# Value columns in pairs with rotating states, and another order of scaling, copying and fetching in the expert stage

**Profile.** One profiled execution on the slowest core, in us unless ns is written; L12 is line 12 of the kernel. 1 busy time (PEld: TensorE's weight loads), 2 busy tenths in 40 slices (PEclk: granted clock), 3 DMA queues, 4 the chain that ended last, 5 costly groups with the idle time before them and its releaser, 6 DMA issues.

```text
span 651.6 us, 9719 instructions
## 1 busy us (share of the span) xinstructions
PE 533.9 (82%) x3239; PEld 422.6 (65%) x3239; DVE 378.5 (58%) x669; ACT 290.5 (45%) x530; POOL 268.0 (41%) x253
## 2 busy tenths in 40 slices
PE   2686778998989778787987789999999977998940
PEld 1463225675657456556864279999999977998940
DVE  3368998769784997673443153345544575465430
ACT  5466016632931263127331075456544666664430
POOL 2022433333242545351152442545554465556444
PEclk9979779999997988898996789999999998999995
DMA  7541321233222142005014223323433255434321
GB/s 231 151 136 63 115 80 65 67 105 100 87 85 77 66 134 77 16 24 172 2 33 161 107 98 84 54 39 98 119 44 52 33 169 182 133 100 104 51 37 22
DMA packets 40916, 58.18 MB, mean 89 GB/s; under 512 B 6677, under 2 KB 27178, under 8 KB 40746
## 3 DMA queue, kind: packets, MB, share of 16 engines
q1 hardware_dynamic: 31498, 47.07, 21.9%
q0 software_dynamic: 9376, 10.57, 9.2%
HBM read 46.67 MB, written 12.26 MB: 90 GB/s over the span
## 4 chain that ended last, share of the span: by engine, by line
PE 22%; issue 13%; DMA 8%; POOL 5%; DVE 2%; ACT 1%; POOLq 1%; DVEq 0%; ACTq 0%
DMA landing<-normed_rows,row_in 6%; POOL out_dram L573 2%; PE up_ps L352 2%; PE ring L608 2%; PE up_ps L354 2%; PE up_ps L353 2%; DMA out_dram<-y_out,row_out 2%; POOL routing_table L534 2%; PE ring L352 1%; PE ring L353 1%; PE res_ps L354 1%; PE mix_ps L354 1%; PE ring L354 1%; PE res_ps L353 1%; PE mix_ps L352 1%
## 5 line engine op out<-in xcount | busy, mean ns | idle before, releaser
L526 POOL TENSOR_TENSOR qs<-state,q_sb 128x512 f32<-128x512 f32 x64 | 81.9, 1280 | 189.1 <-DVE state L1311 189.1
L573 POOL DMA_INDIRECT out_dram<-y_out,row_out x42 | 80.6, 1919 | 90.1 <-DVE y_out L1616 77.5
L1311 DVE TENSOR_TENSOR_SCAN state<-decay,kv 128x512 f32<-128x512 f32 x64 | 78.8, 1232 | 1.3 <-POOL qs L526 1.3
L1299 DVE TENSOR_TENSOR kv<-vrep,k_sb 128x512 f32<-128x512 f32 x64 | 74.1, 1159 | 2.6
L1224 ACT CAST hidT<-hid 128x1024 fp32r<-128x1024 f32 x42 | 42.1, 1050 | 70.0 <-PE res_ps L354 63.5
L560 POOL DMA_INDIRECT landing<-normed_rows,row_in x48 | 49.6, 1032 | 25.7 <-POOL row_in L557 17.1
L534 POOL DMA_INDIRECT routing_table<-record,where x32 | 36.6, 1143 | 51.3 <-DVE where L1437 43.4
L352 PE MATMUL up_ps<-xT,ew 128*128 128x256 f32 x168 | 49.3, 294 | 9.8 <-DVE xT L1587 8.1
L1601 DVE TENSOR_TENSOR hidT<-hid,hidT 128x1024 fp32r<-128x1024 f32 x42 | 49.7, 1224 | 12.7 <-ACT hidT L1224 12.7
L352 PE MATMUL ring<-ew,hidT 128*128 128x256 f32 x168 | 48.5, 289 | 2.7 <-DVE hidT L1601 2.7
L1080 ACT ACTIVATE act<-up_ps 128x512 f32<-128x512 f32 x24 | 14.3, 597 | 79.4 <-PE up_ps L354 79.4
(11 more groups left out here) (234 smaller groups left out, 1384.3 us busy)
## 6 DMA issues: line engine op xcount, KB each, us to landing
vrep<-v_rows SPq DMA_DIRECT2D x64, 256.0 KB, 3.2
raw_e<-in_L_ffn_fc_w_dram SPq DMA_DIRECT2D x16, 1024.0 KB, 5.7
xin<-in_L_attn_x_dram SPq DMA_DIRECT2D x4, 512.0 KB, 5.2
v_rows<-vT SPq DMA_DIRECT2D x8, 256.0 KB, 3.1
out_dram<-x SPq DMA_DIRECT2D x4, 512.0 KB, 2.9
normed_rows<-x SPq DMA_DIRECT2D x4, 512.0 KB, 3.2
raw<-in_L_attn_W_dram SPq DMA_DIRECT2D x2, 704.0 KB, 8.2
b_bc<-in_L_ffn_fc_b_dram SPq DMA_DIRECT2D x1, 1024.0 KB, 5.5
```

What stands on the lines that cost most here:

```text
L526: nc.gpsimd.tensor_tensor(qs[d % QS][:], state[d % 2][:], q_sb[b % 2][:], ALU.mult).then_inc(qs_ready, 1)
L573: nc.gpsimd.indirect_dma_start(out=out_rows, out_offset=bass.IndirectOffsetOnAxis(ap=row_out[:, h:h + 1], axis=0), in_=y_out[:, h, :], in_ ...
L1299: V.tensor_tensor(kv[d % 2][:], vrep[n % NR][:], k_sb[b % 2][:], ALU.mult).then_inc(kv_ready, 1)
L1311: V.tensor_tensor_scan(state[d % 2][:], decay[b % 2][:], kv[d % 2][:], 0.0, ALU.mult, ALU.add).then_inc(state_ready, 1)
```

**Timings so far.**

| what | value |
|---|---|
| time, median of 3 runs | 658.19 us (657.24 to 660.73) |
| the profiled execution | 653.33 us, span 651.6 us |
| TensorE busy | 533.9 us (82%) |
| VectorE busy | 378.5 us (58%) |
| ScalarE busy | 290.5 us (45%) |
| GpSimd busy | 268.0 us (41%) |
| state scan, VectorE, 64 times | 78.8 us, 1232 ns each |
| `kv` product, VectorE, 64 times | 74.1 us, 1159 ns each |
| `qs` product, GpSimd, 64 times | 81.9 us, 1280 ns each |
| adds to the output, GpSimd, 42 times | 80.6 us, 1919 ns each |

**Computes.**

```python
x = x + attn(layernorm(x))            # attn returns x' + MLP(rmsnorm(x'))
# inside attn: 16 heads, key width 8, value width 16; per token t and value column d
S[:, d] = S[:, d] * exp(gate_t) + k_t * v_t[d]      # state: a scan along the tokens
o_t[d]  = sum_k q_t[k] * S[k, d]
# then: normalise o per head, times silu(g), times Wo, residual, SwiGLU MLP of width 704
x = x + moe(layernorm(x))             # top 2 of 8 experts, gelu MLP 256 -> 1024 -> 256,
                                      # each expert's rows weighted and added back
```

**Patch.** The `kv` product is done for two columns at once, two steps ahead of the scan, into four buffers; the states rotate over eight buffers instead of two, and the waits between VectorE and GpSimd are loosened to match. In the expert stage VectorE scales tile i (`weigh`) ahead of copying tile i+3 (`hand_over`); GpSimd's loop ends one tile earlier, so one fetch is left out; and the last tile's bias and scaling go by halves. The rest of the diff lets sequences be cut into units of other widths (`UNITS`), with the four units left at 512 tokens, so that nothing else changes.

```diff
-        kv = [s1(f"kv{i}", [P, L]) for i in range(2)]
-        state = [s1(f"state{i}", [P, L]) for i in range(2)]
+        kv = [s1(f"kv{i}", [P, L]) for i in range(4)]
+        state_all = s1("state_all", [P, HD, L // 2])
+        def state(u, d):
+            if UNITS[u] == TT:
+                i = 2 * (d % (HD // 2))
+                return state_all[:, i:i + 2, :].rearrange("p i t -> p (i t)")
+            return state_all[:, d, 0:WIDTH[u]]
...
             def key_value(b, d):
...
-                late(dve, state_ready, n - 1)
-                V.tensor_tensor(kv[d % 2][:], vrep[n % NR][:], k_sb[b % 2][:], ALU.mult).then_inc(kv_ready, 1)
+                late(dve, state_ready, n - 3)
+                w = WIDTH[b]
+                V.tensor_tensor(kv[n % 4][:, 0:w], vrep[n % NR][:, 0:w], k_sb[b % 2][:, 0:w], ALU.mult).then_inc(kv_ready, 1)
             def scan(b, d):
                 n = HD * b + d
                 if n == 0:
                     key_value(0, 0)
-                if n + 1 < HD * B:
-                    key_value((n + 1) // HD, (n + 1) % HD)
+                    key_value(0, 1)
+                if n % 2 == 0:
+                    for ahead in (n + 2, n + 3):
+                        if ahead < HD * U:
+                            key_value(ahead // HD, ahead % HD)
...
-                late(dve, qs_ready, n - 1)
-                V.tensor_tensor_scan(state[d % 2][:], decay[b % 2][:], kv[d % 2][:], 0.0, ALU.mult,
+                late(dve, qs_ready, n - 3)
...
+                V.tensor_tensor_scan(state(b, d), decay[b % 2][:, 0:w], kv[n % 4][:, 0:w], initial, ALU.mult,
                                      ALU.add).then_inc(state_ready, 1)
...
             # GpSimd, expert stage
-            last = first_tile(pool, E, less=1)
+            last_but_one = first_tile(pool, E, less=2)
             for h in range(PAIR):
                 add_rows(0, h)
             fetch(4)
-            with pool.Fori(1, last) as i:
+            with pool.Fori(1, last_but_one) as i:
                 for h in range(PAIR):
                     add_rows(i, h)
                 fetch(i + 4)
             for h in range(PAIR):
-                add_rows(last, h)
+                add_rows(last_but_one, h)
+            for h in range(PAIR):
+                add_rows(last_but_one + 1, h)
...
             # VectorE, expert stage
                 hid_low(start)
-                hand_over(start + 2)
                 if e > 0:
                     weigh(lasts[e - 1])
+                hand_over(start + 2)
...
                         hid_low(i + 1)
+                        weigh(i)
                         hand_over(i + 3)
-                        weigh(i)
-            add_bias(lasts[E - 1], E - 1)
-            weigh(lasts[E - 1])
+            for h in range(PAIR):
+                add_bias(lasts[E - 1], E - 1, [h])
+                weigh(lasts[E - 1], [h])
```

More of the change, by code:

```diff
@@ L48, in build @@
     ORDER = [m * DB + q for m in range(2) for q in list(range(0, DB, 2)) + list(range(1, DB, 2))]
+    UNITS = [4, 4, 4, 4]
+    U = len(UNITS)
+    T0 = [sum(UNITS[:u]) for u in range(U + 1)]
+    WIDTH = [P * n for n in UNITS]
     x_rows = x.rearrange("b l d -> (b l) d")
@@ L56, in build @@
     normed_tiles = normed_dram.rearrange("(n p) d -> p n d", p=P)
-    v_dram = [nc.dram_tensor(f"v_rows{b}", [2 * P, L], F32, kind="Internal").ap() for b in range(B)]
+    v_dram = [nc.dram_tensor(f"v_rows{b}", [2 * P, WIDTH[b]], F32, kind="Internal").ap() for b in range(U)]
     table_dram = nc.dram_tensor("routing_table", [P * E * COLS, 4], I32, kind="Internal").ap()
@@ L80, in build @@
         oT_ps = [mix_ps[:, 2 * m:2 * m + 2, :].rearrange("p t d -> p (t d)") for m in range(2)]
+        first_of = [T0[u] * P % L == 0 for u in range(U)]
         x3_ps = [up_ps[kb][:] for kb in range(KB)]
@@ L122, in build @@
         stats = s1("stats", [P, TT, 6])
-        mv = [s1(f"mv_b{b}", [P, TT, 2]) for b in range(B)]
-        small = [s1(f"small_b{b}", [P, 10, TT]) for b in range(B)]
+        mv = [s1(f"mv_b{b}", [P, UNITS[b], 2]) for b in range(U)]
+        small = [s1(f"small_b{b}", [P, 10, UNITS[b]]) for b in range(U)]
         decay_bias = s1("decay_bias", [P, 2])
-        xin = [s1(f"xin{i}", [P, TT, D]) for i in range(4)]
+        xin = [s1(f"xin{i}", [P, UNITS[i], D]) for i in range(U)]
         wo = s1("wo", [P, 2, D])
@@ L317, in build @@
         v_stored = [sem(f"v_stored{m}") for m in range(2)]
-        ld_xs = [sem(f"ld_x{i}") for i in range(B)]
+        ld_xs = [sem(f"ld_x{i}") for i in range(U)]
         ld_b2 = sem("ld_b2")
@@ L446, in _ @@
                 spread_v(0, d)
-            load(3)
+            for b in range(3, U):
+                load(b)
             sp.dma_start(w2[:, 0:MB - 1, :],
@@ L458, in _ @@
             sp.dma_start(table_view, fill[:]).then_inc(filled, 16)
-            for p in range(B):
+            for p in range(U):
                 for d in range(NR, HD):
@@ L613, in zn_turn @@
                         pe.wait_ge(silu_ready, 2 * (b - 1) + kb + 1)
-                    for t in range(TT):
-                        pe.wait_ge(zn_ready, TT * b + t + 1)
+                    for t in range(UNITS[b]):
+                        pe.wait_ge(zn_ready, T0[b] + t + 1)
                         last = nc.tensor.transpose(ring[kb][:, t * P:(t + 1) * P], zn[:, t, kb * P:(kb + 1) * P], ident[:])
@@ L624, in low_rank @@
                 for kb in range(KB):
-                    last = product(ring[0][:], [w[:, kb].rearrange("p r c -> p (r c)") for w in wkg1],
-                                   [z[:, kb, :] for z in znT], kb == 0, kb == KB - 1)
+                    last = product(ring[0][:, 0:WIDTH[b]], [w[:, kb].rearrange("p r c -> p (r c)") for w in wkg1],
+                                   [z[:, kb, 0:WIDTH[b]] for z in znT], kb == 0, kb == KB - 1)
                 last.then_inc(kg1_ps, 1)
@@ L632, in queries @@
                 for kb in range(KB):
-                    last = product(ring[1][:], [w[:, 0, kb, :] for w in wqk], [z[:, kb, :] for z in znT],
+                    last = product(ring[1][:, 0:WIDTH[b]], [w[:, 0, kb, :] for w in wqk], [z[:, kb, 0:WIDTH[b]] for z in znT],
                                    kb == 0, kb == KB - 1)
@@ L645, in keys @@
                 for kb in range(KB):
-                    last = product(ring[1][:], [w[:, 1, kb, :] for w in wqk], [z[:, kb, :] for z in znT],
+                    last = product(ring[1][:, 0:WIDTH[b]], [w[:, 1, kb, :] for w in wqk], [z[:, kb, 0:WIDTH[b]] for z in znT],
                                    kb == 0, kb == KB - 1)
@@ L659, in values @@
                 for kb in range(KB):
-                    last = product(v_out(b)[m][:],
+                    last = product(v_out(b)[m][:, 0:WIDTH[b]],
                                    [w[:, kb, m * DB:(m + 1) * DB, :].rearrange("p d h -> p (d h)") for w in wv],
-                                   [z[:, kb, :] for z in znT], kb == 0, kb == KB - 1)
+                                   [z[:, kb, 0:WIDTH[b]] for z in znT], kb == 0, kb == KB - 1)
                 last.then_inc(v_ps, 1)
@@ L675, in gates @@
                 for kb in range(KB):
-                    last = product(ring[m][:],
+                    last = product(ring[m][:, 0:WIDTH[b]],
                                    [w[:, kb, m * DB:(m + 1) * DB, :].rearrange("p d h -> p (d h)") for w in wg],
-                                   [z[:, kb, :] for z in znT], kb == 0, kb == KB - 1)
+                                   [z[:, kb, 0:WIDTH[b]] for z in znT], kb == 0, kb == KB - 1)
                 last.then_inc(g_ps, 1)
@@ L730, in mlp_turn @@
                         pe.wait_ge(logits_read, b)
-                    for t in range(TT):
-                        pe.wait_ge(zn2_ready, TT * b + t + 1)
+                    for t in range(UNITS[b]):
+                        pe.wait_ge(zn2_ready, T0[b] + t + 1)
                         last = nc.tensor.transpose(up_ps[kb][:, t * P:(t + 1) * P], x1[:, t, kb * P:(kb + 1) * P], ident[:])
@@ L744, in mlp_up @@
                 for kb in range(KB):
-                    last = product(up_ps[0][:], [w[:, kb, f * P:(f + 1) * P] for w in w1], [z[:, kb, :] for z in zn2T],
+                    last = product(up_ps[0][:, 0:WIDTH[b]], [w[:, kb, f * P:(f + 1) * P] for w in w1],
+                                   [z[:, kb, 0:WIDTH[b]] for z in zn2T],
                                    kb == 0, kb == KB - 1)
@@ L752, in mlp_gate @@
                 for kb in range(KB):
-                    last = product(up_ps[1][:], [w[:, kb, f * P:(f + 1) * P] for w in w3], [z[:, kb, :] for z in zn2T],
+                    last = product(up_ps[1][:, 0:WIDTH[b]], [w[:, kb, f * P:(f + 1) * P] for w in w3],
+                                   [z[:, kb, 0:WIDTH[b]] for z in zn2T],
                                    kb == 0, kb == KB - 1)
@@ L759, in mlp_down @@
                 if f == 0:
-                    pe.wait_ge(x1_ready, 2 * (b + 1))
```

(50 more changed lines are left out.)

363 lines of the change are left out of this document (191 added, 172 removed).

**After the run.** Change in run time: -3.7%.

The kernel after took 633.31 us (median of 4 runs, 631.25 to 636.39) beside 657.72 us for the kernel before in the same job: a ratio of 0.9631, 95% interval 0.957 to 0.969, or 24.4 us less. The forecast time was 637 us.

What follows compares the result with a forecast made beforehand. It took VectorE to pace attention's scan, and a loop of gather, copy, scaling and adds to pace the later expert tiles. Terms 2 + 12 + 7 = 21 us, from 658.2 to 637 us, range 627 to 647.

Steps and rivals of the forecast that it cites:

- Attention: "2 us in all": Attention scan: if it excludes GpSimd's product, a pair still costs some 6.0 us; only handshakes and a little overlap won, 2 us.
- VectorE waits for TensorE in the MLP steps anyway: MLP steps: VectorE was said to wait for TensorE there anyway; no gain in us was given for them.
- The rotating states: Attention: the states in rotating buffers, like the pairs, were said to remove no work; no separate gain was given.
- Tiles: "of the 15 us of idle time I count 12": Expert stage, 518 to 629.5 us: scaling ahead of copying was to win 12 of TensorE's 15 us idle time.
- GpSimd's own work, about 10 us a tile, fits beneath TensorE's 11 us: Expert stage: once the loop is cut, GpSimd's 10 us a tile was to fit beneath TensorE's 11 us.
- Tail: 7 us: Behind TensorE's end: a 5.0 us gather wait and an unneeded fetch leave the path, winning 7 of 22 us.
- The way to a slower end: Expert stage: scaling waits for earlier adds, the copy comes later, TensorE starves and its clock falls: 663 us; slower 0.04.

**Why the prediction came out as it did.**

The total was forecast well (21 us less forecast, 24.4 us measured), but two of its three terms were off, in opposite directions: attention gave more than 8 us above its term, the tiles some 6 us below theirs. That the total lies so near is in part luck. The main cause of the measured outcome is two changes of order on VectorE, of nearly the same size. The pairs in attention give 10.7 us (with the old expert stage the kernel took 646.95 us, against 657.7 us before). Scaling ahead of copying gives 9.9 us (with the copy first again it took 643.2 us, against 633.3). The cut fetch and the last tile in halves give the remaining 3.8 us (646.95 less 643.2); the runs of these two kernels overlap, but the tail was 4.4 us shorter.

- *Attention: "2 us in all". This step failed, by its size.* The forecast took the scan to exclude GpSimd's query product as the `kv` product does, so that a pair still costs about 6 us. That mechanism held: a query product that ran beside a scan took 2.10 us instead of 1.27. But a pair fell from 6.05 to 5.53 us, since GpSimd's start now lies beneath a scan; the first sequence, of 16 steps, ended 3.4 us earlier (the head's norm starts at 95.1 instead of 98.5 us). Left out altogether was what VectorE's pace does to TensorE. In the third and fourth sequence TensorE waits for routing numbers and for query products, which stand behind the scan's steps on VectorE and GpSimd (3.05 and 4.04 us), and in the 6 us slices that hold the end of those waits its granted clock was 0.55 and 0.80. In the kernel after the waits were 2.58 and 2.57 us and the clock stayed at 1.00; these two sequences became 4.2 and 4.5 us shorter (from one head's norm to the next). With dummy products in the two waits, and nothing else changed in the kernel before, it took 650.2 us: 7.5 us less (3.9 to 12.8). Two scan steps around the waits fell by 2.7 and 1.6 us with these dummies, by 2.6 and 2.2 us with the pairs. But the pairs do not always keep the clock. With two states instead of eight it read 0.72 behind the wait in the third sequence (2.95 us), and with half of the expert stage's adds left out, on another chip, again 0.72 behind 2.58 us; the sequence took 65.5 and 69.3 us there, against 63.5 in the kernel after and 67.8 before. The forecast's sentence that VectorE waits for TensorE in the MLP steps anyway fits the second sequence, which won nothing (60.6 and 60.8 us). How the 10 us divide between shorter steps and kept clock is not settled.
- *The rotating states: no term of their own.* That was right: with two states instead of eight the kernel took 634.3 us, against 633.3.
- *Tiles: "of the 15 us of idle time I count 12". This step failed.* The loop named by the forecast (copy waits for the gather, scaling for the copy, adds for the scaling, gather for the adds) was there and was cut: VectorE's wait for gathers fell from 35.7 to 8.0 us. But "GpSimd's own work, about 10 us a tile, fits beneath TensorE's 11 us" left out the landing of the adds, which the next scaling has to wait for. GpSimd's busy time itself was below the forecast's figure, 7.0 us a tile before and 7.5 after in the last eight turns among the tiles (from the 14th split of a tile's input to the 22nd). At two tiles the loop of adds, from one scaling to the next, took 13.4 and 13.3 us. In the first of them 3.7 us went to issuing the first add beside VectorE's split of weights, 1.8 us to the second, and 6.2 us until they had landed while weights were loading. Waits for the free buffer, five with 13.4 us in all, the two longest of 4.2 and 4.4 us at these tiles, took the place of the old one. So these eight turns, which hold most of TensorE's idle time, became some 6 us shorter (from 103.1 us as the mean of four profiles that copy first to 97.4 us for two that scale first), about half of the forecast. With half of the adds left out these turns took 91.9 us without such a wait, and the kernel 627.1 us. In the first 13 turns, where TensorE is busy for 99%, no order changed anything.
- *Tail: 7 us.* This held: the time behind TensorE's last product went from 22.0 to 14.1 us, 7.9 us less. With the copy first again it was 17.6 us, so 4.4 us are from the cut fetch and the halves, and 3.5 us from the order. As forecast, the last scaling waits for the earlier adds to land.
- *The way to a slower end* was that the scaling, ahead of the copy, would wait for earlier adds and hold up the copy. It happened (waits of 4.2 and 4.4 us), but it cost less than the wait that it replaced (13.4 us in all, against the 27.7 us by which the wait for gathers shrank).

**What to carry to other kernels.**

When an engine's waits are shortened, ask what its followers do in them: a wait of TensorE can cost more than its own length where the clock falls behind it (here 1.6 to 2.7 us came back at a wait once dummy products stood in it). A loop through a DMA is not cut by removing one wait from it: sum the whole loop that is left, with the time from issue to landing beside the traffic of that stage, before taking the next engine's pace as the new bound. And where two engines' operations exclude each other, as here, another order won only the starts that it hid, 0.5 us in a pair of steps.

**What the runs showed of the hardware.**

- GpSimd's issue of an indirect add took 1.5 to 1.6 us alone and up to 3.7 us where it began while VectorE ran a split of weights (two float32 operands from SBUF, 2.29 us each). In the kernels before and after, all 24 issues that began during a split ended 1.4 to 1.5 us behind that split's end, about their length alone. The three that began ahead of a split and were still under way at its start took 1.62 to 1.63 us, so whichever began first was not held up. The Trainium skill, "DMA: Bandwidth & Descriptors", section "SWDGE vs HWDGE vs iDMA", says that GpSimd writes the descriptors for its transfers into rings in SBUF, and that VectorE locks it out of them in its 2-port performance modes. These times show such a delay beside an ordinary subtraction of two operands; which access it waits for, no run tells.
- At one tile of the kernel after, the landing of the adds took 6.2 us from the end of the issue while the DMA engines were busy with weights (their busy share read 0.91 to 1.05 in the slices from 524 to 530 us).
- Single profiles scatter: the last eight turns of the expert stage took 99.8 to 108.7 us in the four kernels that copy first and 95.8 and 99.0 us in two that scale first, so one pair of traces alone would have put the order's worth anywhere between 1 and 13 us.
